# Two interleaved streams: each engine's program cut at its waits, and given its own row of turns

### What does this kernel compute?

```python
def layer0(x, ctx):
    x = norm(x + top35_attention(x))       # tail 0: 16 heads of 8; 35 sampled keys rank the queries, 35 queries per head attend
    x = norm(x + cross_attention(x, ctx))  # tail 1: 64 context keys, masked softmax
    x = norm(x + gated_ff(x))              # tail 2: int8-like activations, ternary weights, 512 inner
    return x
def layer1(x, ctx):
    x = norm(x + recurrence(x))            # tail 3: rotating, decaying state; one scan over 256 steps
    x = norm(x + cross_attention(x, ctx))  # tail 4
    x = norm(x + conv_ff(x))               # tail 5: w1, depthwise convolution of 3 taps, silu, w2
    return x
```

### Which lines change?

The stage tables, `LAG` and `order()` go. The generators get bare `yield`s ahead of nearly every wait, so that a stage falls into several pieces. Inner helpers become generators too. `TURNS` has a row of digits per engine: 0 is the next piece of stream 0, 1 of stream 1, 2 of `prepare`; `program` takes pieces as the row says. The rows hold 505 turns for TensorE, 426 for ScalarE, 69 for GpSimd and 1024 for VectorE, and are independent of one another. Counted along VectorE's row, stream 1 is up to 37 pieces ahead of stream 0 (of 505 for each stream); the rows end nearly level. Instructions, operands and buffers stay the same. The wait for the ternary weights is made by VectorE as well, before stream 0's first gated feed-forward, and TensorE's small sum of the weights now waits for stream 0's fourth ranking maximum.

```diff
-LAG = 0.0
-SPAN_CROSS = {"rank0_": 5, "rank1_": 5, "shift": 3, "scores0_": 5, "scores1_": 5, "values": 4, "unturn": 3}
...
+TURNS = {
+    "tensor": (
+        "101110100101110101001000211011001001101010111101000101101101010111000101000111001111010001101110101001100000110101101111"
...
+    "gpsimd": (
+        "010110012110101001110010011010110010010100110101100111000110101010010"
+    ),
+    "vector": (
+        "110012101111010110100010102011010101201010101010101010001010010011021212021102110101120100112010110011021020210210010101"
...
-            ways = [passes(streams[0]), passes(streams[1]), ((0, stage) for stage in prepare())]
-            at = [next(way, None) for way in ways]
-            for _, n, turn, stage in order():
-                while at[n] == (turn, stage):
-                    at[n] = next(ways[n], None)
-            assert at == [None] * 3, at
+            ways = [passes(streams[0]), passes(streams[1]), prepare()]
+            for way in ways:
+                next(way, None)
+            for n in TURNS[name]:
+                next(ways[int(n)], None)
+            assert all(next(way, "end") == "end" for way in ways), name
...
                 yield f"unturn{h}"
                 for b in range(NB):
+                    yield
                     dve.wait_ge(x.tu.sem, x.tu.by(b + 1))
                     o = s.bank[:, 2 + b, :].rearrange("p (q m) -> p q m", m=32)[:, :, 0:2 * (DK + 1)].rearrange("p q (a n) -> p q a n", a=2)
                     dve.reciprocal(s.xden[:, b, :, :], o[:, :, :, DK]).then_inc(x.di.sem, 1)
+                    yield
                     dve.wait_ge(x.di.sem, x.di.by(b + 1))
...
                 yield from quantise(s, 0, 2)
+                if s.turn == 0:
+                    yield
+                    dve.wait_ge(k_tern.sem, 1)
...
                 pe.wait_ge(k_abs.sem, 5)
+                after(pe, streams[0].a_max, NT, 0)
                 mm(streams[0].bank[:, 3, 0:5], ones[:, 0:P], abs_sum[:, :], start=True, stop=True).then_inc(k_sum.sem, 1)
```

More of the change, by code:

```diff
@@ L51 @@
 PASSES = ROUNDS // 2
-LAG = 0.0
-SPAN_A = {"keys0": 3, "project": 6, "sample": 2, "sample_keys": 3, "centre": 4, "measure": 8, "candidates": 1, "top_k": 9, "slots": 2, "hot": 3.5,
-          "gather": 4, "turn_hot": 5, "attend": 2, **{f"attend_{j}": 2.2 for j in range(6)}, "values": 6, "scatter": 7}
-SPAN_TAIL = {"turn": 2, "turned": 1.5, "out": 2, "sum": 3, "power": 1.5, "norm": 1.5}
-SPAN_CROSS = {"rank0_": 5, "rank1_": 5, "shift": 3, "scores0_": 5, "scores1_": 5, "values": 4, "unturn": 3}
-SPAN_B = {"quant0": 5, "qturn0": 1.5, **{f"ff{t}": 6 for t in range(NT)}}
@@ L58 @@
-SPAN_STATE = {"keys1": 4, "feat2": 1.5, "state": 2.5, "scan": 5}
-SPAN_CONV = {"quant1": 5, "qturn1": 2, "inner": 4, "conv": 8, "act": 4, "peak": 3, "scale": 2, "round": 4}
-PREP_AT = {"angle": 2, "trig": 6, "abs": 8, "logit": 12, "sum": 28, **{f"double{k}": 30 + 3 * k for k in range(8)}, "round0": 54, "round1": 58, "clamp": 62}
+TURNS = {
+    "tensor": (
+        "101110100101110101001000211011001001101010111101000101101101010111000101000111001111010001101110101001100000110101101111"
+        "110111110001001001100100000101111111100110011000001111000010010010110001011010111011011101111000001000010000000111101101"
+        "101011111010100100111100100100101111101100010011101111111011010000100001000010110100001010001001010110001110011001100001"
+        "010101101111110111110001001010100100000101111111100101011001001101001000101001011000101011011011011101111000000000100100"
+        "0001000111110101101000000"
+    ),
+    "scalar": (
+        "111011201000021010110101101101010010111010100011010011011110001010101010011111010000100110011111110111001000110010100101"
+        "111101110101100100010101010000000101111100010111110110000101101100010000001100011110100001100101111100001001011111011111"
+        "110111011010001100001000010011000001001010010101110110001010101011111110110010001100100101011111101101101001001011010000"
+        "000100110111000101111101010010100111000100000000110110110100000010"
+    ),
+    "gpsimd": (
+        "010110012110101001110010011010110010010100110101100111000110101010010"
+    ),
+    "vector": (
+        "110012101111010110100010102011010101201010101010101010001010010011021212021102110101120100112010110011021020210210010101"
+        "001101011111011111111101010101010100100000000011010101100101111001111101111101011111101110110110111011100100101001010001"
+        "101101101100011101111010101000010111011011110101010000011000000011110100101011101111111000100100000100000000011011100111"
+        "000000000000100000111010011110110011101110011110110010000000000000001110111101101111011111110110011111101101111110111101"
+        "000010100110000000100101010101011101010010000010000010111000011111111110110100000010100001001001000101000000111101001100"
+        "100010110100000011000100100010110111111101111110110101001101000001000000110101101001111100001111111111010111111011011101"
+        "011100111010001001001000111101011010101111001101011010011111111110100010110001000001111101010101101101011101001000010000"
+        "001000000101100011011100000000001000000000101110011011111001110110011110110000010000000000001111011001110110110101010001"
+        "0100101011010110101001000101100101000101010101101001000000001100"
+    ),
+}
@@ L387, in after, with program @@
             eng.wait_ge(step.sem, step.by(k, turn))
[L389 to L409, removed]
+        def program(name, round_of, prepare):
             def passes(s):
                 for s.turn in range(PASSES):
-                    for stage in round_of(s):
-                        yield s.turn, stage
-            ways = [passes(streams[0]), passes(streams[1]), ((0, stage) for stage in prepare())]
-            at = [next(way, None) for way in ways]
-            for _, n, turn, stage in order():
-                while at[n] == (turn, stage):
-                    at[n] = next(ways[n], None)
-            assert at == [None] * 3, at
+                    yield from round_of(s)
+            ways = [passes(streams[0]), passes(streams[1]), prepare()]
[4 more added lines that the diff above has]
+            assert all(next(way, "end") == "end" for way in ways), name
         block = ctx.enter_context(nc.Block())
@@ L625, in turn @@
                     last.then_inc(s.a_pt.sem, 1)
-                scores(0)
-                scores(1)
+                yield from scores(0)
+                yield from scores(1)
                 for j in range(6):
                     yield f"attend_{j}"
-                    turn(j)
+                    yield from turn(j)
                     if j + 2 < 6:
-                        scores(j + 2)
+                        yield from scores(j + 2)
                 yield "values"
@@ L774, in gated_ff @@
                     if t == 0:
+                        yield
                         pe.wait_ge(s.quant[0].tc.sem, s.quant[0].tc.by(1))
                         pe.wait_ge(k_tern.sem, 1)
-                        gate_up(0)
+                        yield from gate_up(0)
                     if t + 1 < NT:
-                        gate_up(t + 1)
+                        yield from gate_up(t + 1)
+                    yield
                     pe.wait_ge(s.f_hq.sem, s.f_hq.by(t + 1))
@@ L924, in exps @@
                     last.then_inc(s.a_exp.sem, 1)
-                exps(0)
+                yield from exps(0)
                 for j in range(6):
@@ L930, in attention @@
                     if j + 1 < 6:
-                        exps(j + 1)
+                        yield from exps(j + 1)
                     nc_ = min(2, CH - 2 * g)
+                    yield
                     act.wait_ge(s.a_pt.sem, s.a_pt.by(j + 1))
@@ L988, in gated_ff @@
                     if t == 0:
-                        gate(0)
+                        yield from gate(0)
                     if t + 1 < NT:
-                        gate(t + 1)
+                        yield from gate(t + 1)
+                    yield
                     act.wait_ge(s.f_sc.sem, s.f_sc.by(4 * t + 3))
@@ L1048, in _ @@
             act.wait_ge(k_ready.sem, 1)
[L1049 removed]
+            program("scalar", whole_round, prepare)
         @block.gpsimd
@@ L1158, in add_and_normalise @@
                     c = slice(2 * b, 2 * b + 2)
+                    yield
                     dve.wait_ge(t_.o[n].sem, t_.o[n].by(b + 1))
                     tt(s.Y[:, c, :], s.tiles_of(out_bank(n, b))[:, c, :], res[:, c, :], ALU.add).then_inc(t_.y[n].sem, 2)
-                    statistics(s, h, n, b)
+                    yield from statistics(s, h, n, b)
                 yield from normalise(s, h, n)
@@ L1170, in scale_and_normalise @@
                         stt(s.Y[:, t, :], s.tiles_of(out_bank(n, b))[:, t, :], s.h_out[:, t:t + 1], s.X[n][:, t, :], ALU.mult, ALU.add).then_inc(t_.y[n].sem, 1)
-                    statistics(s, 1, n, b)
+                    yield from statistics(s, 1, n, b)
```

(10 more changed lines are left out.)

45 lines of the change are left out of this document (41 added, 4 removed).

### What does the profiler show before the change?

How to read it: one execution, slowest core, us unless ns; L and a number is a source line. 1 busy time by engine, 2 the same in 40 slices (tenths; PEclk the granted TensorE clock), 3 DMA queues, 4 the chain that set the end, 5 groups by cost and what they waited for, 6 DMA issues and landing times.

```text
span 664.0 us, 7466 instructions
## 1 busy us (share of the span) xinstructions
PE 405.9 (61%) x2730; PEld 282.9 (43%) x2730; DVE 405.9 (61%) x1081; ACT 241.4 (36%) x504; POOL 88.6 (13%) x90
## 2 busy tenths in 40 slices
PE   2681999797244669730488288979923464993132
PEld 2551779555012535420256176965511143453011
DVE  1389771363566756459976855235356658525997
ACT  1700550215434221568022037012643441164911
POOL 5210010200000220006042000020010022001411
PEclk9885985699555759955558689568965556896655
DMA  8300000000000100000000000000000000000000
GB/s 332 123 1 0 1 1 0 0 2 1 0 0 1 28 1 1 1 0 0 1 32 1 0 1 1 1 0 2 1 0 0 0 1 0 2 1 0 0 0 33
DMA packets 5508, 9.53 MB, mean 14 GB/s; under 512 B 1248, under 2 KB 2784, under 8 KB 5344
## 3 DMA queue, kind: packets, MB, share of 16 engines
q1 hardware_dynamic: 5472, 9.06, 3.9%
HBM read 8.01 MB, written 1.05 MB: 14 GB/s over the span
## 4 chain that ended last, share of the span: by engine, by line
DVE 42%; PE 38%; ACT 12%; issue 4%; POOL 2%; DMA 1%; SPq 1%; POOLq 0%; DVEq 0%; ACTq 0%
DVE xmax L1282 6%; PE bank L640 4%; DVE work L1394 4%; PE bank L688 3%; PE bank L560 3%; PE bank L654 3%; DVE stats L1134 3%; PE bank L709 3%; ACT work L922 2%; PE bank L712 2%; DVE XB L1400 2%; PE bank L744 2%; ACT CTX L971 2%; DVE Y L1160 2%; PE bank L584 2%
## 5 line engine op out<-in xcount | busy, mean ns | idle before, releaser
L1067 POOL TENSOR_TENSOR rstd<-var_e,minus_half 128x4 f32<-128x4 f32 x24 | 25.5, 1062 | 433.9 <-DVE var_e L1142 433.9
L1282 DVE TENSOR_REDUCE xmax<-bank 128x16 f32<-128x1024 f32 x32 | 36.6, 1218 | 35.2 <-PE bank L701 35.2
L960 ACT ACTIVATE work<-bank 128x1024 f32<-128x1024 f32 x32 | 31.0, 1022 | 53.5 <-PE bank L712 52.3
L876 ACT ACTIVATE X_even<-Y,shift,rstd 128x128 f32<-128x128 f32 x24 | 10.6, 487 | 88.0 <-DVE shift L1146 88.0
L823 PE MATMUL bank<-C,XB 128*128 128x128 f32 x16 | 5.5, 447 | 50.5 <-DVE XB L1400 50.5
L1293 DVE RECIPROCAL xden<-bank 128x32 f32<-128x32 f32 x16 | 5.6, 350 | 45.3 <-PE bank L751 45.3
L640 PE MATMUL bank<-work 128*112 128x32 f32 x160 | 28.1, 358 | 0.0
L1160 DVE TENSOR_TENSOR Y<-bank,XB 128x256 f32<-128x256 f32 x24 | 10.0, 416 | 29.6 <-PE bank L503 29.6
L640 PEld LDWEIGHTS bank<-work 128*112 128x112 f32 x160 | 28.1, 289 | 0.0
L1102 POOL TENSOR_TENSOR work<-work 128x1024 f32<-128x1024 f32 x8 | 21.2, 2645 | 39.6 <-DVE work L1394 37.1
L1394 DVE SCALAR_TENSOR_TENSOR work<-work,BI 128x256 f32<-128x256 f32 x32 | 25.4, 869 | 0.0
(11 more groups left out here) (247 smaller groups left out, 1132.5 us busy)
## 6 DMA issues: line engine op xcount, KB each, us to landing
RD<-in_rounds SPq DMA_DIRECT2D x8, 256.0 KB, 4.9
FFW<-in_weights SPq DMA_DIRECT2D x1, 1280.0 KB, 8.4
MT<-in_mask_t SPq DMA_DIRECT2D x4, 256.0 KB, 5.5
out<-X_even SPq DMA_DIRECT2D x4, 256.0 KB, 2.0
W<-in_weights SPq DMA_DIRECT2D x1, 768.0 KB, 9.7
W<-in_weights SPq DMA_DIRECT2D x1, 512.0 KB, 5.5
RD<-in_rounds SPq DMA_DIRECT2D x4, 128.0 KB, 3.5
M<-in_mask SPq DMA_DIRECT2D x4, 128.0 KB, 4.7
```

What stands on the lines that cost most here:

```text
L876: fn(s.X[n + 1][:, t, :], s.Y[:, t, :], ACT.Identity, bias=s.shift[:, t:t + 1], scale=s.rstd[:, t:t + 1]).then_inc(t_.x[n].sem, 1)
L960: fn(s.PT[:, b, 2 * g:2 * g + 2, :], s.bank[:, 2 * g:2 * g + 2, :], ACT.Exp, scale=SCALE).then_inc(x.exp.sem, 1)
L1067: pool.tensor_tensor(s.rstd[:, :], s.var_e[:, :], minus_half[:, :], ALU.pow).then_inc(t_.rs[n].sem, 1)
L1282: red(s.xmax[:, b, :, 2 * g:2 * g + 2, 16:18].rearrange("p m j i -> p j m i"), s.bank[:, 2 * g:2 * g + 2, :].rearrange("p j (m i n) -> p j ...
```

### What were the times without the change?

| | |
|---|---|
| time, median of 3 (lowest to highest) | 667.98 us (666.0 to 668.48) |
| profiled execution: time, span | 665.89 us, 664.0 us |
| TensorE matmul busy | 405.9 us (61%), 2730 instructions |
| TensorE weight loads busy | 282.9 us (43%) |
| VectorE busy | 405.9 us (61%), 1081 instructions |
| ScalarE busy | 241.4 us (36%), 504 instructions |
| GpSimd busy | 88.6 us (13%), 90 instructions |
| mean granted TensorE clock | 0.707 of full speed |
| data moved | 9.53 MB, nearly all in the first 35 us |

### Faster or slower?

Faster: a run takes 10.9% less time than it did.

The changed kernel takes 594.15 us (median of 4 executions, 593.49 to 596.14) against 668.03 us for the kernel before on the same chip: a ratio of 0.8906, 95% interval 0.8889 to 0.8924. The profiled spans are 591.7 and 664.0 us, 72.3 us apart. The forecast was 606 us, in a range of 568 to 645 us.

What follows compares the result with a forecast made beforehand. The prediction held that no engine bounds the kernel, since both streams want the same engine. Two thirds of 97.6 us idle, put at about 62 us, taken from 668 gave 606 us, 8 times in 10 between 568 and 645 us.

Steps and rivals of the forecast that it cites:

- No engine bounds the kernel; both streams want the same engine: Whole kernel: the chain that ended last is 42% VectorE, 38% TensorE, 12% ScalarE, as both streams stand in the same stage.
- Passing to the other stream at each wait, and drifting apart: All engines: one stream's TensorE stage can cover the other's VectorE stage; no work is removed; no separate size given.
- Drift on each engine by itself: Engine orders: the change lets the streams drift apart on each engine by itself; no separate size given.
- The sum: two thirds of 97.6 us idle, about 62 us: Four stretches: the busiest engine idles 97.6 us together; two thirds, put at about 62 us, was to come back.
- A denser TensorE: TensorE's clock: may be granted more than the 0.66 to 0.74 of the four stretches; counted only in the range.
- Where it was to come from: Time in which even a stretch's busiest engine idles: 70 less 41.55, 60 less 39.50, 72 less 51.94, 70 less 41.39 us.
- the four stretches: Parts of the profile before, 70, 60, 72 and 70 us long, whose busiest engine idles 97.6 us together.
- The wait of 18.0 us for the convolution's products: TensorE in the convolution: waits 18.0 us at a time, one of three kinds of wait totalling 131 us.
- The way to the other side: Fixed rows fitting other durations add stalls: half of 131 us returns, only 40 us won, about 693 us; slower: 0.11.

### Why was the prediction right?

**The main cause.** The change saves 74 us because it joins two things that cost time when they are alone: it lets one stream run ahead, by 18 to 30 us at most tails, so that the streams want different engines, and it divides the stages at their waits, so that an engine can take the other stream's work inside a stage. With the drift alone, in whole stages, the kernel took 700.73 us, and 701.58 us with stage times measured instead of guessed. With the pieces alone, the streams in step, it took 683.38 and 686.77 us. With both, from one simple list of times, it took 607.64 us, and with the rows of the change 594.15 us. Before was 668.03 us. The whole stages were tried 9.5 to 26 us apart and in one order common to all engines; other offsets, and whole stages in an order of each engine's own, stay open.

**No engine bounds the kernel; both streams want the same engine.** Right for the whole span: the shares of the chain stayed near 40% for each of TensorE and VectorE, and the order of the same instructions alone gave 11%. By stage it is less so: in the convolution before, VectorE was busy for 48.63 of 56.12 us, and in the attention TensorE for 85.25 of 106.38 us. The Trainium skill, Perfetto Trace Analysis, section Optimization Strategy, says that where the most contended engine changes over time, interleaving the regimes may help. The runs agree with it only in part: interleaving equal stages piece by piece was slower by 16 to 18 us, interleaving different ones as whole stages was slower by 32 us or more, and interleaving different ones piece by piece was faster by 61 us or more.

**Passing to the other stream at each wait, and drifting apart.** The prediction named both and added them up as one mechanism, and the runs bear that out: neither has a gain of its own. It did not say that each would lose alone. In step, alternating pieces delayed a hand-over: eight ranking reductions that ran back to back in 9.14 us took 13.35 us.

**Drift on each engine by itself.** This step was too strong. One common order of the pieces for all four engines already gave 61 of the 74 us. What remains is 13 us between that order, with the streams 10 to 16 us apart, and the rows of the change, with 18 to 30 us; which of the two brings it stays open.

**The sum: two thirds of 97.6 us idle, about 62 us.** Near in total, and by luck in its parts. (Two thirds of 97.6 is 65 us, so the sum by its own words gives 603 us.) The 97.6 us were the idle time of the busiest engine in four stretches of the profile before, between tails 0 and 5 of the first round and tails 0 and 2 of the second. From one tail to the next, in the mean of the two streams, these parts gave 36 us, little more than half of the 62. The other half of the 72 us of span came where the sum had put nothing: 19 us from the second round's attention, 11 us from the start to the first tail 0, 7 us from the later stages of the second round.

**A denser TensorE.** The prediction counted a higher clock only in its range. The mean clock rose from 0.707 to 0.776, and TensorE was busy 25.1 us less for the same matmuls. On the chain that ended last TensorE has 38% of 664.0 us before and 42% of 591.7 us after, about 250 us each time; and 25.1 us would be a third of the 74 us even if all of it lay on the chain. So the shorter matmuls are not the main cause; how much of the gain they are was not separated. Whole stages with measured times had a clock of 0.745 and were slower by 34 us. VectorE's 12.6 us less busy time is no gain by itself either: with pieces in step VectorE was busy for 379.0 us, 26.9 us less than before, and the kernel was slower.

**Where it was to come from.** Half right. The prediction took 20.1 us of its idle time from a stretch that is mostly convolution (260 to 332 us), and a stream's way through the convolution took 56.1 us before and 56.0 us after. The gated feed-forward gave 15 us, 52.1 to 37.1 us, and the attention gave most, 106.4 to 87.2 us, though none of the four stretches lay in it. The total came out near because these errors went in both directions. The wait of 18.0 us for the convolution's products, which the prediction names, is the longest of eight that come to 50.5 us.

**The way to the other side.** The prediction feared rows that fit other durations than the chip's, for about 693 us. The rows of the change did not show that, and no run tried rows made for other durations. Orders that put a stream's work behind the other's waits cost 32 to 82 us here (701 to 750 us), more than the 25 us that the prediction allowed for.

### What carries over to other kernels?

Two independent streams on engines that run in order need both an offset and a fine grain: look in the trace at how far apart the streams close the same stage (2.2 us before, 18 to 30 us after), and at whether an engine can leave a stage at its waits. Test the two together before either is given up, for here each alone made the kernel 2 to 5% slower, and 12% in an order that placed whole stages too early. A fixed order pays where ready work stands behind the other stream's wait, so place work at the time at which it can run, not at the time at which the engine comes free: for whole stages that was worth 48 us (749.69 to 701.58 us), though it did not make them faster than before.

### What did the hardware show?

**TensorE's clock changed with the order of work.** The same instructions had a mean granted clock of 0.707 before and 0.776 after. In the gated feed-forward before, TensorE worked 18.12 of 52.11 us, with waits of 2 us between short groups, and its granted clock was 0.51, the lower of its two levels (1.2 GHz). After, with stream 0's cross attention in those gaps, the first stream's feed-forward ran at 0.80, and a matmul of 128x512 took 0.38 us in place of 0.63. The other stream's, from 162.99 to 202.74 us, was back at 0.50. So in the first of the two the filled gaps also brought shorter matmuls, in the second they did not.

**VectorE was held while GpSimd added.** In the convolution before, VectorE's multiply-adds of 128x256 took 476 ns in the median and 2577 ns at the most, beside GpSimd adds of 2460 ns; the 128x4 shift of the normalisation took 160 ns in the median and 1223 ns at the most, beside a GpSimd add of 1260 ns. The Trainium skill, SBUF — State Buffer, section Who interferes with whom, states that a VectorE instruction with two SBUF inputs and a GpSimd instruction that reads SBUF exclude each other for a whole instruction; these lengths agree, since the short one lasts as long as the add beside it. The change lessened this and did not end it: the 32 multiply-adds took 25.4 us in all before and 20.1 us after, still up to 2558 ns, and the shift took 1.22 us again at 144.00 us of the profile after, and 2.31 us at the most, beside an add of 2.46 us.
